# Product of Silu and up kept in its PSUM bank in a routed-experts FFN, with the up products waiting for the low half

## The diff under test

VectorE's product is written over the up product in bank B and no longer over `hid`. ScalarE's copy to `hh` and VectorE's subtraction to `hl` read it from there. The gate product of chunk c now waits only for the Silu of chunk c - 2, and the up product of chunk c has a wait of its own, for the `hl` of chunk c - 2, because bank B is now read until then. The number and the sizes of the operations stay.

```diff
@@ ScalarE, high(c) @@
-                    act.activation(hh[0:r, c % 2, 0:n], hid[0:r, c % 2, 0:n], ACT.Copy).then_inc(hh_ready, 1)
+                    act.activation(hh[0:r, c % 2, 0:n], ps[B_BANK[c % 2]][0:r, 0:n], ACT.Copy).then_inc(hh_ready, 1)
@@ VectorE, low(c) @@
-                    dve.tensor_tensor(hl[0:r, c % 2, 0:n], hid[0:r, c % 2, 0:n], hh[0:r, c % 2, 0:n].bitcast(F32),
+                    dve.tensor_tensor(hl[0:r, c % 2, 0:n], ps[B_BANK[c % 2]][0:r, 0:n], hh[0:r, c % 2, 0:n].bitcast(F32),
                                       ALU.subtract).then_inc(hl_ready, 1)
@@ VectorE, compute @@
-                    dve.tensor_tensor(hid[0:r, c % 2, 0:n], hid[0:r, c % 2, 0:n], ps[B_BANK[c % 2]][0:r, 0:n], ALU.mult)\
+                    dve.tensor_tensor(ps[B_BANK[c % 2]][0:r, 0:n], hid[0:r, c % 2, 0:n], ps[B_BANK[c % 2]][0:r, 0:n], ALU.mult)\
                         .then_inc(h_done, 1)
@@ TensorE, compute @@
                         if c >= 2:
 
-                            pe.wait_ge(h_done, g * NC + (c - 1))
+                            pe.wait_ge(silu_done, g * NC + (c - 1))
                         up(c, n, 0)
                         if count is not None:
                             count(c, 0)
+                        if c >= 2:
+
+                            pe.wait_ge(hl_ready, g * NC + (c - 1))
                         up(c, n, 1)
```

## What the kernel has to compute

```python
def _swiglu(x, w1, w2, w3):
    a = x @ w1
    return a * jax.nn.sigmoid(a) * (x @ w2) @ w3
...
out = _swiglu(x, sw1, sw2, sw3)
for e in range(E):
    out = out + _swiglu(x, w1[e], w2[e], w3[e]) * weights[..., e:e + 1]
```

## Baseline

| What | before |
|---|---|
| median of 3 runs | 946.02 us |
| the profiled execution, its own time | 947.08 us |
| its span in the trace | 945.1 us |
| TensorE busy | 890.7 us (94%) |
| VectorE busy | 589.8 us (62%) |
| ScalarE busy | 462.5 us (49%) |
| GpSimd busy | 301.1 us (32%) |
| mean granted TensorE clock | 0.982 |

### Profiler output for the unedited kernel

One profiled execution on the slowest core, in us unless ns is written; L12 is line 12 of the kernel. 1 busy time (PEld: TensorE's weight loads), 2 busy tenths in 40 slices (PEclk: granted clock), 3 DMA queues, 4 the chain that ended last, 5 costly groups with the idle time before them and its releaser, 6 DMA issues. The chain is left out here.

```text
span 945.1 us, 19911 instructions
## 1 busy us (share of the span) xinstructions
PE 890.7 (94%) x6356; PEld 862.5 (91%) x6356; DVE 589.8 (62%) x1198; ACT 462.5 (49%) x927; POOL 301.1 (32%) x238
## 2 busy tenths in 40 slices
PE   4999998999998998999899999999998998999993
PEld 3888887999998998999899989999998998999992
DVE  6276769773446564457665777576586876866561
ACT  3476124333345463446544556463565665655541
POOL 4000032047603105111441344414154525553351
PEclk9999998999999999999999999999999999999997
DMA  9990222323315145114642466353346656664222
GB/s 341 307 252 1 101 68 71 123 77 107 103 36 166 47 113 133 29 29 122 177 123 62 140 163 204 91 145 92 95 130 207 196 148 168 203 169 137 51 36 70
DMA packets 62904, 118.96 MB, mean 126 GB/s; under 512 B 7072, under 2 KB 36136, under 8 KB 62832
## 3 DMA queue, kind: packets, MB, share of 16 engines
q1 hardware_dynamic: 42224, 94.75, 33.2%
q0 software_dynamic: 9968, 12.61, 7.6%
q10 hardware_dynamic: 10672, 11.09, 3.8%
HBM read 93.49 MB, written 26.32 MB: 127 GB/s over the span
## 5 line engine op out<-in xcount | busy, mean ns | idle before, releaser
L1020 DVE TENSOR_TENSOR hl<-hid,hh 128x256 fp32r<-128x256 f32 (+3 forms) x286 | 180.0, 629 | 157.8 <-ACT hh L651 157.6
L1235 PE MATMUL bank<-xTh,w_high 128*128 128x256 f32 (+4 forms) x1144 | 257.5, 306 | 10.0 <-issue 7.2
L454 POOL TENSOR_TENSOR w_low<-stage,w_high 128x768 fp32r<-128x768 f32 x72 | 130.1, 1818 | 422.6 <-DVE xTl L861 272.9
L1235 PE MATMUL bank<-xTh,w_low 128*128 128x256 f32 (+4 forms) x1144 | 250.8, 300 | 0.0
L1235 PE MATMUL bank<-xTl,w_high 128*128 128x256 f32 (+4 forms) x1144 | 250.1, 300 | 0.5 <-DVE xTl L861 0.5
L651 ACT ACTIVATE hh<-hid 128x256 fp32r<-128x256 f32 (+3 forms) x286 | 130.8, 457 | 232.8 <-DVE hid L1030 128.3
L1030 DVE TENSOR_TENSOR hid<-hid,bank 128x256 f32<-128x256 f32 (+3 forms) x286 | 133.9, 468 | 95.4 <-PE bank L1235 92.7
L1235 PEld LDWEIGHTS bank<-xTh,w_high 128*128 128x128 f32 (+1 forms) x1144 | 180.1, 187 | 14.1 <-issue 9.2
L1235 PEld LDWEIGHTS bank<-xTl,w_high 128*128 128x128 f32 (+1 forms) x1144 | 184.7, 187 | 1.4 <-DVE xTl L861 0.9
L1235 PEld LDWEIGHTS bank<-xTh,w_low 128*128 128x128 f32 (+1 forms) x1144 | 185.2, 187 | 0.5
L1246 PE MATMUL bank<-w_low,hh 128*128 128x256 f32 (+1 forms) x682 | 176.8, 285 | 0.6 <-ACT hh L651 0.6
(11 more groups left out here) (161 smaller groups left out, 660.1 us busy)
## 6 DMA issues: line engine op xcount, KB each, us to landing
stage<-in_w_ffn SPq DMA_DIRECT2D x170, 384.0 KB, 3.4
expert_inputs<-fill SPq DMA_DIRECT2D x19, 546.0 KB, 13.1
xg<-expert_inputs ACTq DMA_DIRECT2D x23, 409.5 KB, 4.2
adj_sb<-in_adjT SPq DMA_DIRECT2D x1, 7744.0 KB, 24.0
stage<-in_w_ffn SPq DMA_DIRECT2D x17, 304.0 KB, 2.8
out<-token_sums SPq DMA_DIRECT2D x1, 1354.0 KB, 6.1
token_sums<-ysb ACTq DMA_DIRECT2D x3, 384.0 KB, 3.0
token_sums<-ysb,dest POOLq DMA_INDIRECT x51, 4.2
```

What stands on the lines that cost most here:

```text
L454: pool.tensor_tensor(piece(WL, j), raw(e, j), piece(WH, j).bitcast(F32), ALU.subtract).then_inc(low_pool, 1)
L1020: dve.tensor_tensor(hl[0:r, c % 2, 0:n], hid[0:r, c % 2, 0:n], hh[0:r, c % 2, 0:n].bitcast(F32), ALU.subtract).then_inc(hl_ready, 1)
L1235: last = pe.matmul(ps[bank[c % 2]][0:r, 0:n], w[:, o:o + r], x[:, k, 0:n], start=(s == 0), stop=(s == len(terms) - 1))
```

## Forecast, written ahead of the run

The prediction took TensorE, busy 94% of the span, to set the pace in the experts, so only its standing still could change. It summed 946.0 - 6.5 + 3.5 = 943.0 us, range 936 to 950.

## On the chip

The edit cost 0.88% of the run time.

The changed kernel takes 954.1 us (median of 8 runs, 950.6 to 958.3) against 946.09 us before (8 runs, 941.78 to 949.15). The ratio is 1.0088, 95% interval 1.0057 to 1.0119: slower by 8 us. The profiled execution took 951.7 us with a span of 949.8 us, 4.7 us longer than the span before; it is one of the quicker of its eight runs, so the two traces show a little over half of the difference.

A forecast was written before the change was run, and what follows sets the result against it.

The forecast's parts named there:

- The subtraction gets as short as the product: VectorE's subtraction, one source now in PSUM: from 629 to 468 ns mean, 46 us less VectorE work, nearly all off the path.
- Half of TensorE's 10.7 us wait for the low half goes away: TensorE's matmuls in the experts: the low half comes earlier, gaining half of 10.7 us; with the 1.3 us, about 6.5 us.
- The 1.3 us wait for the product goes away: TensorE's matmuls in the experts: the gate product now waits for the earlier Silu, so 1.3 us is gained.
- The wait comes one up and one high down product earlier, 3.5 us: TensorE before the up product: low half needed earlier, mostly with room left; where weight splits pile up, 3.5 us lost.
- The strongest way to slower, weight splits that push the low half back in ten more chunks by 1 us each: VectorE's SBUF-only weight splits push the low half past the new wait: about 952 us; slower by over 0.5% given 0.17.
- The operands in PSUM: Rival from the experiments: products and halves in PSUM cost the time through slower operations or accesses disturbing TensorE; no chance given.

## Looking back

### Why the prediction was wrong

The forecast was 943.0 us, 936 to 950; the kernel takes 954.1 us, slower by 8 us. The cause is the place of the new wait. At four places VectorE stands about 5 us until the scatter-add of the block before has landed, with the low half of chunk 7 behind it in its queue. TensorE used to reach for that low half only at the low down product of chunk 7, after the up product of chunk 9 and the high down product of chunk 7 (0.70 and 0.48 us). With the change it stops in front of that up product. With VectorE's address fetch put two chunks later, where VectorE stands 3.0 us in place of 21.4 us over the whole run, the changed kernel took 934.99 us and the unchanged one 933.88 us: 1.1 us of the 8.0 us were left.

**"The subtraction gets as short as the product": right.** Its maximum fell from 2.182 to 0.560 us, and all of them from 180.0 to 135.6 us, 44 us less where 46 were forecast. VectorE reading two SBUF operands while GpSimd reads SBUF fits the long ones: in the kernel before, the two-tile subtractions that ran beside a weight split of GpSimd took 1.16 us on the average and the others 0.43 us; in the changed kernel both took 0.42 us. The Trainium skill states this on its page "SBUF — State Buffer", in the section "Who interferes with whom": a VectorE instruction with two SBUF inputs contends with a GpSimd instruction that reads SBUF, one with at most one (outside the 2-port modes) does not. The traces agree: with the product kept in SBUF and only the waits moved, the maximum stayed at 1.984 us.

**"Half of TensorE's 10.7 us wait for the low half goes away": this is the step that failed.** The profile names the subtraction as the releaser, and the prediction took its length for the cause. But 10.15 of the 10.7 us lay in four waits, each right behind VectorE's stand for a scatter (20.0 us in four waits of VectorE, in a row that the prediction didn't look at). There the subtraction itself takes 0.42 us, and making it shorter gains nothing. Only the fifth wait, 0.51 us, stood behind a long subtraction, of 2.18 us. The 5.4 us set down as a gain became a loss: the four waits grew to 14.0 us, and all waits for the low half to 16.4 us.

**"The 1.3 us wait for the product goes away": it was replaced.** In about the same place late in the run, the changed kernel waits 1.49 us for the low half; the kernel before had lost 1.83 us there, the 1.32 us for the product and the fifth wait.

**"The wait comes one up and one high down product earlier, 3.5 us": the mechanism was right, the place and size were not.** The prediction read one chunk in which the low half had 2.03 us to spare, and 0.84 us with the new wait. That was read rightly, and such chunks show no stop. But the next low down product of that same block is one of the four that wait, 2.56 us, and the prediction's rows ended ahead of it. A stop already there begins 1.18 us of work earlier, whatever the spare elsewhere; as the scatters do not land at quite the same time in the two executions, the four waits grew by 0.50, 1.09, 0.95 and 1.31 us, 3.85 us in all. Two new waits in the first block add 0.88 us, and around the ends of the four stops the clock was low for longer in the profiled pair (the missing share comes to 3.4 us before and 6.9 us after). These terms do not add up to the difference: the stretch with the four stops took 2.46 us longer in that pair, while the later fetch took away 6.9 us of the 8.0 us between the medians. The stretch ahead of it, 3.05 us, holds low clock that the unchanged kernel, with the later fetch, shows too. So the traces show where the loss comes about and the runs how large it is, but the terms stay open.

**The strongest way to slower, weight splits that push the low half back in ten more chunks by 1 us each: not what happened.** With the waits moved and the product left in SBUF, sixteen waits appeared that stand behind long subtractions beside a GpSimd split, 8.0 us in all, and the kernel took 957.2 us. With the product in PSUM, as changed, they are gone, so the shorter subtraction does pay: it keeps the earlier wait from costing there. That the time ended near the 952 us that the prediction gave for this way is luck, as it came by another.

**The operands in PSUM: not the cause.** With the later fetch, the changed kernel has them and is within 1.1 us of the unchanged one, and 102.15 us of undisturbed work before took 101.92 us after. No run shows the product in PSUM slowing the kernel; it just has little to give where TensorE waits for VectorE's stand and not for a long subtraction.

What stays open is how much of the 8 us is the slower clock. The mean granted clock was 0.969 to 0.980 in eight executions of the changed kernel and 0.978 to 0.985 in seven of the kernel before, so it has a share. At one and the same mean clock the changed kernel is still slower, by 7 us at 0.978 (two executions of each) and 5 us at 0.980 (one against two), so by these few executions the clock is the smaller part. With the wait one product earlier still the kernel took 8.8 us more, of which the waits themselves show 5.6 us; in its profiled run all four stops came with about half the clock, but this was not taken apart by a run of its own.

### What to carry to other kernels

A wait that names an instruction as its releaser says what came last, not what was late: before a shorter instruction is counted as a gain, look at what its own engine stood for just ahead of it. Moving a wait forward costs nothing where the slack is larger than the move, and about its full distance at every place where the engine already stops, so count the stops that exist, and find what stands behind each. Here the stand itself was the thing to move: the same one-number move of the address fetch brought the unchanged kernel from 945.14 to 933.88 us.

### What the runs showed of the hardware

The clock behind a stop is not a matter of the stop's length alone: in the kernel before it fell (0.66 over the 5 us from 556 us, 0.50 at its lowest) behind a stop of 2.03 us and stayed at 1.00 behind one of 2.67 us, and in the changed kernel it stayed at 1.00 behind one of 3.51 us and fell to 0.57 behind one of 3.12 us. At one place near 302 us TensorE waited 2.88 us before the change and 2.90 us after, and the 4 us from 304 us ran at 1.00 in the one trace and at 0.57 in the other. With all four stops between 3.37 and 4.90 us, as with the wait one product earlier, it fell each time.
